# Attention on a graph in two steps: a prologue in another order, and the adjacency products of step 0 at another distance from their tile

**Profile.** The page is one execution under the profiler, slowest core; times in us unless marked ns, Lnnn a source line. Parts: engine busy times, 40 slices in busy tenths (PEclk is TensorE's granted clock), DMA queues, the critical chain, the costliest instruction groups (busy, mean ns, idle before and its releaser), DMA issues.

```text
span 2973.6 us, 40591 instructions
## 1 busy us (share of the span) xinstructions
PE 2913.3 (98%) x11978; PEld 2063.4 (69%) x11978; DVE 2594.0 (87%) x8090; ACT 2218.2 (75%) x3047; POOL 1046.6 (35%) x1519
## 2 busy tenths in 40 slices
PE   7799999999999999999999999999999999999999
PEld 4688888888888887644566666666666666666666
DVE  7788888888888888465499999999999999999996
ACT  5878888887788885584578787777878787878781
POOL 1444555555545442135112223232323232323223
PEclk9899999999999999999999999999999999999999
DMA  4222222222222221100211121111111121111111
GB/s 148 70 65 68 62 65 68 64 65 65 65 67 62 65 64 43 43 22 24 66 47 58 52 60 50 58 53 57 56 54 57 51 61 50 58 53 58 49 57 33
DMA packets 118023, 173.40 MB, mean 58 GB/s; under 512 B 13424, under 2 KB 52144, under 8 KB 117680
## 3 DMA queue, kind: packets, MB, share of 16 engines
q1 hardware_dynamic: 117248, 169.66, 18.9%
q10 hardware_dynamic: 432, 0.15, 0.0%
HBM read 157.17 MB, written 12.58 MB: 57 GB/s over the span
## 4 chain that ended last, share of the span: by engine, by line
PE 95%; DVE 2%; ACT 1%; issue 1%; POOL 0%; DMA 0%; DVEq 0%; ACTq 0%; POOLq 0%
PE sx L816 44%; PE acc L839 29%; PE tr L828 7%; PE logits L802 4%; PE logits L803 4%; PE sx L892 3%; PE acc L892 3%; PE logits L784 1%; ACT dump L641 1%; PE tr L772 0%; PE tr L875 0%; DVE parts L972 0%; DVE shared L1268 0%; DVE scratch L1263 0%; ACT probs L619 0%
## 5 line engine op out<-in xcount | busy, mean ns | idle before, releaser
L641 ACT ACTIVATE dump<-probs,minus 128x4096 int8<-128x4096 f32 x320 | 1185.1, 3703 | 0.8 <-ACT guess L634 0.3
L839 PE MATMUL acc<-nodes,xt 128*128 128x256 f32 x4096 | 972.0, 379 | 0.6 <-ACT xt L664 0.3
L816 PE MATMUL sx<-big,adj_ring 128*128 128x512 f32 x2048 | 915.2, 592 | 1.1 <-issue 0.8
L839 PEld LDWEIGHTS acc<-nodes,xt 128*128 128x128 f32 x4096 | 771.4, 190 | 200.2 <-issue 103.1
L664 ACT ACTIVATE xt<-tr 128x512 f32<-128x512 f32 x512 | 300.6, 593 | 528.1 <-PE tr L828 492.8
L816 PEld LDWEIGHTS sx<-big,adj_ring 128*128 128x128 f32 x2048 | 372.1, 190 | 387.6 <-issue 387.1
L816 PE MATMUL sx<-nodes,adj_ring 128*128 128x257 f32 x2048 | 483.5, 381 | 0.6 <-DVE rinv L1069 0.6
L447 POOL TENSOR_TENSOR parts<-adj_ring 128x256 f32<-128x256 f32 x256 | 254.0, 992 | 552.2 <-DMA adj_ring<-adj_t_dram 511.5
L816 PEld LDWEIGHTS sx<-nodes,adj_ring 128*128 128x128 f32 x2048 | 373.7, 191 | 47.2 <-DVE rinv L1069 1.0
L1058 DVE TENSOR_SCALAR_CACHE_REDUCE probs<-logits 128x1024 f32<-128x1024 f32 x256 | 304.9, 1219 | 81.8 <-PE tr L828 70.9
L828 PE MATMUL tr<-ident,probs 128*128 128x128 f32 x2048 | 308.0, 273 | 25.9 <-DVE small L1414 25.9
(11 more groups left out here) (265 smaller groups left out, 3230.9 us busy)
## 6 DMA issues: line engine op xcount, KB each, us to landing
adj_ring<-adj_t_dram SPq DMA_DIRECT2D x512, 256.0 KB, 2.8
q_tile<-q_dram SPq DMA_DIRECT2D x128, 64.0 KB, 2.4
nodes<-x_in_dram SPq DMA_DIRECT2D x8, 512.0 KB, 7.9
q_dram<-probs SPq DMA_DIRECT2D x32, 128.0 KB, 2.4
base_dram<-parts SPq DMA_DIRECT2D x32, 128.0 KB, 1.7
parts<-base_dram SPq DMA_DIRECT2D x32, 128.0 KB, 2.2
x_in<-x_in_dram SPq DMA_DIRECT2D x31, 128.0 KB, 2.0
out_dram<-x_in SPq DMA_DIRECT2D x31, 128.0 KB, 3.0
```

The lines of the kernel that those rows point to most:

```text
L641: act.activation(dump[:, :], probs[:, b, :], func, bias=minus[:, e:e + 1], accum_out=into[:, b, e:e + 1]).then_inc(passes_done, 1)
L816: ins = nc.tensor.matmul(sx[:, 0:width], adj_ring[:, k % RING, c, :], src[:, ch, 0:width], start=ch == 0, stop=ch == T - 1)
L839: ins = nc.tensor.matmul(acc[:, 0:D], xt[:, k % 2, j * P:(j + 1) * P], nodes[:, ch, 0:D], start=ch == 0, stop=ch == T - 1)
```

**Old kernel.**

| | before |
|---|---|
| median of 3 runs | 2975.64 us (2974.99 to 2985.98) |
| the profiled execution | 2975.73 us, span 2973.6 us |
| granted clock of TensorE, mean | 0.994 |
| busy: TensorE / VectorE / ScalarE / GpSimd | 98% / 87% / 75% / 35% of the span |
| chain that ended last, by engine | TensorE 95%, VectorE 2%, ScalarE 1%, issue 1% |

**Reference program.**

```python
h = relu(layernorm(x))                       # x: 4096 x 256
S = adj + I                                  # 4096 x 4096
Rf = S / clip(S.sum(axis=1), 1e-12)          # rows scaled
Rb = S / clip(S.sum(axis=0), 1e-12)[:, None] # rows scaled by the sums of columns
Xf = Xb = Xa = h; Z = 0
for s in range(2):
    # logits = (Xa W1) W2 (Xa W3)^T; softmax; keep the largest entries up to a
    # cumulated share of 0.9; softmax of what is kept
    A  = adj_from_feats(Xa, W1, W2, W3)      # 4096 x 4096
    Xf = Rf @ Xf
    Xb = Rb @ Xb
    Xa = A @ Xa
    Z += Xf @ U1[s] + Xb @ U2[s] + Xa @ U3[s]
Y = h + Z
out = x + (layernorm(Y) * gamma + beta)
```

**Change tried.** The rows of a layer norm part are shared by ScalarE (4 of 8), VectorE (2) and GpSimd (2), where ScalarE and VectorE had 4 each; each part is finished before the next one's statistics begin, and its small operations are fused to fewer. Three pieces of product 0 go between the projections, and piece 3 behind the first chunk of logits, which is made when six of the eight groups of keys are complete. Products 1 and 2 and three pieces of product 3 are made before tile 0 (product 1 in the bank `acc`, product 2 in half of the logits' bank). In tiles 1 to 8 three products are spread over four tiles, and from tile 9 on tile t makes the product of t+1. The last product is made in tile 30 instead of tile 29, in the logits' bank. SyncE's loads and VectorE's reads of finished products follow this order. Step 1 has the same order as before.

```diff
@@ -36,7 +36,7 @@
 PER_PART = T // PARTS
 BUFS = 3
 BODY = (T - 5) // BUFS
-LEADS = (2, 1)
+LEADS = (3, 1)
 POINTS = (2, 3)
 AIMS = ((12.0, 14.0), (16.0, 16.0, 16.0, 18.0))
 ROUNDS_OF_8 = (5, 6)
@@ -59,11 +59,40 @@
 PASSES = tuple(1 + 2 * n for n in POINTS)
 SHARE = (0.95, 0.9)
 PASS_AT = ((0, 2, 3, 4, 5), (0, 1, 2, 3, 4, 5, 6))
-FIRST_ADJ = ((0, 1), (2,), (3,), (4,), (5,), (6, 7))
+FIRST_ADJ = ((), (), (4,), (5,), (6,), (7,))
+EARLY_ADJ = {4: (0, 1), 7: (2,)}
+BY_ACT, BY_DVE, BY_POOL = 4, 2, 2
 V_OUT = 6
 INVERT_AT = 1
 V_DVE = T // 2
 ADJ_AT = ((0, 1), (2,), (3,), (4,), (5,), (6,), (7,), ())
+AHEAD = (3, 3)
+FIRST_LATE = ((3,), (4,), (5,), (6,), (7,), (), (), ())
+FOUR_TILES = (((0, 1), (2,), (3,), (4,), (5,), (), (), ()),
+              ((6, 7), (), (8,), (9,), (10,), (11,), (), ()),
+              ((12, 13), (14, 15), (), (), (16,), (17,), (), ()),
+              ((18, 19), (20,), (21,), (22,), (23,), (), (), ()))
+ADJ_LOADS = {1: 4, 2: 5, 3: 6, 5: 7, 6: 8, 7: 9}
+READ_EARLY = {2: 4, 6: 7}
+READ_MID = {3: 5, 7: 8}
+READ_END = {0: 3, 4: 6, 8: 9}
+SETTLED = 9
+for _t in range(SETTLED, T):
+    if _t + 1 < T:
+        ADJ_LOADS[_t] = _t + 1
+        if _t + 4 <= T:
+            READ_END[_t] = _t + 1
+
+
+def pieces_at(t, k):
+
+
+    if t == 0:
+        return [(3, n) for n in FIRST_LATE[k]]
+    if t < SETTLED:
+        first = 4 + (t - 1) // 4 * 3
+        return [(first + n // NPIECE, n % NPIECE) for n in FOUR_TILES[(t - 1) % 4][k]]
+    return [(t + 1, n) for n in ADJ_AT[k]] if t + 1 < T else []
 LOGITS_AFTER = ((0, 3), (2, 5))
 
 
@@ -210,6 +239,14 @@
         sx = ps("sx", [P, BANK])
         mean_at = (acc[:, 0:D], logits[:, 2, 0:D])
 
+        def sums_at(s, u):
+
+            if s == 0 and u == 1:
+                return acc[:, :]
+            if s == 0 and u in (2, T - 1):
+                return logits[:, 3, :]
+            return sx[:, :]
+
         x_loaded = [sem(f"x_loaded{k}") for k in range(2 * PARTS)]
         w_loaded = sem("w_loaded")
         u_loaded = sem("u_loaded")
...
@@ -352,14 +390,16 @@
                     if s:
                         stores = (t * P - 2 * P, t - 1, t * 16 - 16)
                         again = t * P - P
-                    if t == 0:
+                    if s and t == 0:
                         sp.wait_ge(logits_full, T * s * LCH + LCH)
                         load_q(3, 0)
-                    if remain > 4:
+                    if remain > 4 and (s or t > 0):
                         sp.wait_ge(logits_full, (t + 1) * LCH + (T * s * LCH + LCH))
                         load_q(t + 4, (b + 1) % BUFS)
-                    if remain > LEADS[s]:
+                    if s and remain > LEADS[s]:
                         load_adj(t + LEADS[s], range(NPIECE))
+                    elif s == 0 and t in ADJ_LOADS:
+                        load_adj(ADJ_LOADS[t], range(NPIECE))
                     if s:
                         if not isinstance(t, int) or t > 1:
                             store_rows(*stores)
@@ -389,10 +429,14 @@
                         sp.wait_ge(q_first, 32 * (s + 1))
                         for u in range(BUFS):
                             load_q(u, u)
+                    if s == 0 and g >= RING:
+                        load_adj(0, (g,))
                 sp.wait_ge(q_stored, 32 * (NGROUP - 1) * (s + 1))
                 if s == 0:
-                    load_adj(0, range(RING, NPIECE))
-                    for u in range(1, LEADS[0]):
+                    for u in range(1, AHEAD[0] + 1):
+                        if u < BUFS:
+                            sp.wait_ge(logits_full, u * LCH)
+                            load_q(u + 2, u - 1)
                         load_adj(u, range(NPIECE))
                 else:
                     sp.wait_ge(mean_full, 2)
@@ -452,8 +496,16 @@
                         pool.tensor_tensor(out=mine, in0=mine, in1=low, op=ALU.add).then_inc(cols_added, 1)
                     seq.renew()
 
+            for k in range(PARTS):
+                rows = range((k + 1) * PER_PART - BY_POOL, (k + 1) * PER_PART)
+                pool.wait_ge(affine_ready, k + 1)
+                for t in rows:
+                    seq.mark(pool.tensor_scalar(nodes[:, t, 0:D], nodes[:, t, 0:D], ln_a[:, t:t + 1], ln_b[:, t:t + 1], ALU.mult, ALU.add))
+                seq.wait()
+                for t in rows:
+                    pool.tensor_scalar(nodes[:, t, 0:D], nodes[:, t, 0:D], 0.0, None, ALU.max).then_inc(h_pool, 1)
+            seq.renew()
             pool.wait_ge(wq_full, 1)
-            pool.wait_ge(affine_ready, PARTS)
             add_columns(0, range(NPIECE))
             for u in range(1, T):
                 add_columns(u, range(NPIECE))
...
@@ -579,7 +631,8 @@
             def normalise(k):
 
                 act.wait_ge(affine_ready, k + 1)
-                for t in range(k * PER_PART, k * PER_PART + GROUP):
+                first = k * PER_PART
+                for t in (first, first + 1, first + GROUP, first + GROUP + 1):
                     act.activation(nodes[:, t, 0:D], nodes[:, t, 0:D], ACT.Relu, bias=ln_b[:, t:t + 1],
                                    scale=ln_a[:, t:t + 1]).then_inc(h_ready, 1)
 
@@ -587,21 +640,31 @@
             act.dma_start(w2, W2).then_inc(w_loaded, 16)
             act.dma_start(w_kq[:, :, 0:DA], W3.rearrange("(c p) n -> p c n", p=P)).then_inc(w_loaded, 16)
             nc.scalar.preload_act_table(ACT.Sqrt)
+            root_of(0)
             act.wait_ge(wq_full, 1)
             act.activation(w_kq[:, :, DA:P], acc[:, 0:DC * DA].rearrange("p (c n) -> p c n", c=DC), ACT.Copy).then_inc(wq_ready, 1)
-            root_of(0)
-            root_of(1)
             normalise(0)
             act.wait_ge(wqt_full, 1)
             act.activation(wq_t, acc[0:DA, D:2 * D], ACT.Copy).then_inc(wqt_ready, 1)
             transposed(0)
-            for g in range(NGROUP):
-                if g + 2 < PARTS:
-                    root_of(g + 2)
-                if g + 1 < PARTS:
-                    normalise(g + 1)
-                if g + 1 < NGROUP:
-                    transposed(g + 1)
+            root_of(1)
+            transposed(1)
+            normalise(1)
+            root_of(2)
+            high_parts(0, 0)
+            transposed(2)
+            normalise(2)
+            high_parts(0, 1)
+            transposed(3)
+            root_of(3)
+            high_parts(0, 2)
+            transposed(4)
+            normalise(3)
+            high_parts(0, 3)
+            transposed(5)
+            for g in range(4, NGROUP):
+                if g + 2 < NGROUP:
+                    transposed(g + 2)
                 high_parts(0, g)
             nc.scalar.preload_act_table_set("natural_log_exp_and_others")
 
...
@@ -761,8 +824,12 @@
 
             def transpose_group(s, g):
                 G = s * NGROUP + g
-                if s == 0 and g // 2 < PARTS:
-                    pe.wait_ge((h_ready, h_half)[g % 2], (g // 2 + 1) * GROUP)
+                if s == 0 and g % 2 == 0:
+                    pe.wait_ge(h_ready, g // 2 * BY_ACT + BY_ACT // 2)
+                    pe.wait_ge(h_half, (g // 2 + 1) * BY_DVE)
+                elif s == 0:
+                    pe.wait_ge(h_ready, (g // 2 + 1) * BY_ACT)
+                    pe.wait_ge(h_pool, (g // 2 + 1) * BY_POOL)
                 if G:
                     pe.wait_ge(p_xt_ready, G * 2)
                 for c in range(DC):
@@ -789,23 +856,36 @@
                 pe.wait_ge(key_summed, s + 1)
                 nc.tensor.matmul(mean_at[s], key_sum[:, :], wq_t, start=True, stop=True).then_inc(mean_full, 1)
 
+            def logit_chunk(s, t, b, nth, k):
+
+                pe.wait_ge(q_loaded[b], nth * 32 + loads(b, s) * 32)
+                n = t * LCH + (T * s * LCH + k)
+                if n >= 2:
+                    pe.wait_ge(logits_free, n - 1)
+                for j in range(LW // BANK):
+                    cs = slice(k * LW + j * BANK, k * LW + (j + 1) * BANK)
+                    o = logits[:, k % 2 * 2 + j, :]
+                    nc.tensor.matmul(o, q_tile[:, b, 0, :], k_stack[:, cs], start=True, stop=False)
+                    ins = nc.tensor.matmul(o, q_tile[:, b, 1, :], k_stack[:, cs], start=False, stop=True)
+                ins.then_inc(logits_full, 1)
+
             def logit_rows(s, t, b, nth, half):
 
-                pe.wait_ge(q_loaded[b], nth * 32 + loads(b, s) * 32)
                 for k in (2 * half, 2 * half + 1):
-                    n = t * LCH + (T * s * LCH + k)
-                    if not isinstance(t, int) or n >= 2:
-                        pe.wait_ge(logits_free, n - 1)
-                    for j in range(LW // BANK):
-                        cs = slice(k * LW + j * BANK, k * LW + (j + 1) * BANK)
-                        o = logits[:, k % 2 * 2 + j, :]
-                        nc.tensor.matmul(o, q_tile[:, b, 0, :], k_stack[:, cs], start=True, stop=False)
```

(117 more changed lines are left out.)

**Forecast.** TensorE was taken to bound the first attention step. Pieces 19.1, restarts about 3 and end hole 3.8 make 26 us; with 2 to 4 for an earlier start, less about 3 of waits, 27 off: 2948.5 us, range 2938 to 2960.

**Outcome.** Faster: a run takes 1.0% less time than it did.

The changed kernel takes 2947.02 us (median of 4 runs, 2946.83 to 2952.06) beside 2975.61 us before (median of 4): 28.6 us or 1% less. The ratio of the fast executions is on record as 0.9895, with a 95% interval of 0.9869 to 0.9922; the two medians divide to 0.9904, which lies inside it. Forecast were 2948.5 us in a range of 2938 to 2960.

A forecast was written before the change was run, and what follows sets the result against it.

The forecast's parts named there:

- 19.1 us of pieces: First attention step: 11 adjacency pieces of 1.74 us each move ahead of tile 0 into TensorE's first hole, 19.1 us.
- restarts: TensorE before tile 0 and near the step's end: two slow restarts avoided, about 3 us together.
- the hole at the end: Near the first step's end: one product moved from tile 29 to tile 30 fills TensorE's hole, 3.8 us.
- the earlier start: Prologue: VectorE's lighter share may start the first logits 2 to 4 us sooner.
- new waits: Small waits that the change adds, set against the gain: about 3 us.
- GpSimd's pace: Before tile 0: GpSimd's additions at 2.4 us a piece, about 46 us for 19 pieces, may end after the mask.
- VectorE in the short tiles: Tiles 0 to 8 shrink from 35.0 to about 31.4 us, while VectorE has 30.7 us of work plus short waits.
- The rival in which nothing of the work done ahead would be saved: VectorE and ScalarE hold tiles 0 to 8 at 35 us, GpSimd delays tile 0 by 7: about 2983 us; no separate chance.

**Why the prediction was right.**

**The main cause.** TensorE bounds step 0 of this kernel, and the change moved its work into two stretches in which it stood still. The biggest part is the 11 adjacency pieces (of 4 matmuls each) made before tile 0: with the new prologue but without them step 0 ended at 1199.6 us, with them at 1184.3, which is 15.3 us. The earlier first mask is the second part: the new prologue alone brought the end of step 0 from 1207.1 to 1199.6 us, 7.5 us. The lead of one tile at the end is the third: it brought the end from 1184.3 to 1178.6 us, 5.7 us. The sum is 28.5 us, and the measured times differ by 28.6; each part is what it gave on top of the one before, in this order: prologue, pieces ahead, lead at the end. Nothing behind step 0 changed (1766.5 and 1766.4 us).

**Total time.** Predicted 27 us less, measured 28.6. The mechanism held in the main. Three terms were off, and that the total came out so near is partly luck. The sum was 19.1 us of pieces, 3 of restarts, 3.8 of the hole at the end and 2 to 4 of the earlier start, less 3 of new waits, which is 25 to 27; 27 is its upper end. Measured, the earlier start was worth 7.5 us, and the hole at the end with its restart 9.2; against that the new waits, what follows them and a later start of tile 0 by 0.5 us took 8.3. With the 19.1 us of pieces and 1.1 of the restart at tile 0 this makes the 28.6.

**The pieces ahead.** The step said that 11 pieces of 1.74 us, 19.1 us, leave the tiles, and that a restart at low clock is avoided. The tiles of step 0 shrank by 15.8 us (1093.8 with the new prologue alone, 1078.0 with the pieces ahead and the old end), and tile 0 began 0.5 us later (105.8, 106.3). The restart was saved only in part: from the start of tile 0 to its first logits there are two transpose batches, the pieces and one weighted product. Before these took 8.8 us where 6.1 is the full-clock sum, and after 5.9 where 4.3 is the sum: the loss fell from 2.7 to 1.6 us, not to nothing. The distance from 19.1 + 1.1 to 15.3 is 4.9 us. 3.0 of them are more idle time of TensorE in the tiles (6.5, then 9.4), most of it waits for ScalarE's copies; 0.5 is the later start. The rest is what follows a wait: the first product behind one takes 2.00 us in the chain and not 1.73, or two pieces 3.75 and not 3.48, and with the pieces ahead this happens 6 times for once without them, 1.35 us in all.

**The earlier first mask.** I gave 2 to 4 us to the lighter share of VectorE in the norm; tile 0 began 6.8 us sooner. This term was sized too small. With the rows shared and the parts ordered as before, and the rest of the change in place, tile 0 began at 111.7 us and not at 106.4: sharing and order together are worth 5.3 us. The other 1.5 are left for the order of pieces and first logits and for the fused small operations, which no run separates. I had put the gain down to VectorE's share of the rows; the traces point to the order instead. In the old order VectorE makes the statistics of two parts before it finishes one, and the first group's transposes begin 3.3 us later (14.97, 11.69). And ScalarE copies a transposed group only behind its rows of the next part, so that TensorE waits 3.36 us before the fourth group and then projects at a lower clock (3.45 us for 1.88); that group is transposed 5.5 us later (29.33, 23.82) and the last two 5.1. The rows of the last part, which the share of VectorE makes ready sooner, are ready more than 4 us before TensorE comes to them in either kernel. How the 5.3 us split between sharing and order was not tested.

**The end.** I counted 3.8 us for the hole before tile 31, from the chain of waits, and a slow restart. The hole is 6.0 us of waiting, as the list of waits shows: a piece of the chain called issue was only part of it, the rest being charged to what VectorE did. In the kernel that keeps two products of lead to the end, wait and restart were 9.2 us. The lead of one took them away and gave 5.7 us net, because the product that it takes out of tiles 5 to 8 had kept TensorE in step with ScalarE: it costs 2.1 us more of waits for ScalarE's copies and 1.35 us behind them. Forecast were 3.8 and a share of the 3 us for restarts. That is near the net 5.7, but as two errors that cancel, a hole counted too small and a cost counted too small.

**GpSimd's pace.** I feared 2.4 us a piece, 46 us for 19 pieces. Product 1 began at 67.8 us and the last piece ahead ended at 102.7, 1.84 us a piece for TensorE. GpSimd's own additions for a piece follow each other at 1.94 us where nothing disturbs them (90.33 to 92.27 us in the changed kernel). The window of 20 us that I read the 2.4 from held 1.5 us of waits for loads and one addition that took 4.10 us instead of 0.73, so it gave a bound, not the pace. The pieces were done 3.7 us before the mask.

**VectorE in the short tiles.** I feared that tiles 0 to 8 would be held by VectorE, with 30.7 us of work in 31.4. It made no mask late: the only wait for a mask is that of tile 0. What did come late was ScalarE's `xt`, for 4.9 us in all. The rival in which nothing of the work done ahead would be saved (2983 us) is ruled out by the 15.3 us.

**The clock.** In the long hole before the change the granted clock is 0.50, the lower of the two levels (1.2 of 2.4 GHz), and the eight transposes behind the 19.9 us wait took 1.94 us. It is 0.50 once more from 32 to 36 us, behind a wait of 4.6 us between two groups of the prologue, where the changed kernel has 1.00. The mean over the prologue was 0.91 and is 1.00 to two digits. The Trainium skill says in "TensorE: Matmul & The Clock Gate" (Part 1: The HAM clock gate) that the clock is gated to half when the engine has been idle and returns after a spell of work. The traces agree. Behind the 3.7 us wait of the changed kernel the fall came late: the eight transposes ran at 1.00 and took 1.09 us, and the clock was 0.50 from 108 to 111 us and 1.00 again from 112. Of the 28.6 us, 4.6 are less busy time of TensorE for the same 11978 matmuls, which is where a better clock shows.

**What to carry to other kernels.**

When one engine bounds a stage, list the places where it waits in that stage and ask which independent work can be put there; the gain is the work moved, less the waits that come up where it was taken from, here 15.3 us of 19.1. Shorten the chain that ends the hole as well, because its gain adds to the other (7.5 us here). The traces also suggest, though no run tried it alone, to put a short copy that another engine waits for ahead of work that itself has to wait: with the copy behind such work TensorE stood still for 3.36 us. Read the width of a hole from the list of waits and not from the "issue" piece of a chain, and an engine's pace from an undisturbed row of its operations and not from a window with waits in it.

**What the runs showed of the hardware.**

A big operation of VectorE can stop GpSimd's. GpSimd's addition of 128x256 takes 0.73 us, but two in the prologue of the changed kernel took 4.72 and 4.80 us. GpSimd first:

```profile
84.39 4.72 POOL L491 TENSOR_TENSOR parts<-adj_ring 128x256 f32<-128x256 f32 x1
...
90.33 0.73 POOL L491 TENSOR_TENSOR parts<-adj_ring 128x256 f32<-128x256 f32 x1
...
101.96 4.80 POOL L491 TENSOR_TENSOR parts<-adj_ring 128x256 f32<-128x256 f32 x1
```

```profile
83.77 4.76 DVE L1352 SCALAR_TENSOR_TENSOR scratch<-probs,small 128x4096 f32<-128x4096 f32 x1
...
101.69 4.48 DVE L1482 SCALAR_TENSOR_TENSOR probs<-probs,small 128x4096 f32<-128x4096 f32 x1
```

Each long addition begins just behind the start of such an operation of VectorE and ends just behind its end. The Trainium skill, "SBUF — State Buffer" (SBUF: two separate sides), says that the two engines share a pair of ports as an exclusive lock, that an operation of VectorE with two inputs in SBUF contends for it with an operation of GpSimd that reads SBUF, and that the one that starts first holds it for the whole instruction while the other blocks. These rows agree: the two operations of VectorE read `probs` as both inputs, start first, and the additions end 0.6 us behind them. It is not rare. Of the 256 such additions of the changed kernel the median takes 0.73 us and the longest 4.94. The two shown did not put off tile 0, as the last piece ahead was done 3.7 us before the mask.

VectorE can be slowed beside GpSimd as well. Four rows of the norm, which have one tensor input, took 2.55 us for 1.38 beside a row of short GpSimd additions, a single one up to 0.95 us for 0.41. Whether this is the same lock was not tried; VectorE was slowed here and not stopped.

Small operations of VectorE are not of one length. One instruction of the cut search, one 128x2 or 128x3 operation, in the changed kernel and in the one that has the sharing and the order of the norm from before:

```profile
L1233 DVE TENSOR_TENSOR at_points<-at_points,points x64: 160/161/416, 79.4 to 2875.2; 128x2 f32<-128x2 f32 x32, 128x3 f32<-128x3 f32 x32
```

```profile
L1211 DVE TENSOR_TENSOR at_points<-at_points,points x64: 160/163/651, 84.6 to 2893.9; 128x2 f32<-128x2 f32 x32, 128x3 f32<-128x3 f32 x32
```

The medians are alike (161 and 163 ns), but single ones take up to 651 ns. Over the part behind step 0 VectorE was busy 1580.5 us in the second kernel and 1563.4 in the first, with 5090 instructions in both, and that part took 13.6 us longer. Which instructions are slow differs from program to program, though they are the same operations, and executions of one program differ too (2953.12 to 2965.86 us). Why was not tried. A difference of some 10 us in the total time of this kernel should be traced to a place in the span before it is believed.
